# A new order of steps in the opening, attention 1 and the first MLP of a four-layer cross-attention kernel

**Trace summary.** One profiled execution on the slowest core, in us unless ns is written; L12 is line 12 of the kernel. 1 busy time (PEld: TensorE's weight loads), 2 busy tenths in 40 slices (PEclk: granted clock), 3 DMA queues, 4 the chain that ended last, 5 costly groups with the idle time before them and its releaser, 6 DMA issues.

```text
span 864.7 us, 18162 instructions
## 1 busy us (share of the span) xinstructions
PE 826.6 (96%) x6175; PEld 710.3 (82%) x6175; DVE 571.6 (66%) x1909; ACT 462.1 (53%) x1170; POOL 305.4 (35%) x380
## 2 busy tenths in 40 slices
PE   6989889999999999999999999999999999999898
PEld 5766668876666789999999999988999999998697
DVE  3758866667988775666666656865666665665664
ACT  3447753257878555545455455555555545454531
POOL 9247821137667342122222222343233232222210
PEclk9999989999999999999999999999999999999999
DMA  9500000001010011120120123201120121110001
GB/s 251 162 1 2 2 1 2 0 5 59 2 38 2 2 48 26 51 62 25 38 62 25 38 63 95 77 13 48 53 61 23 41 61 26 38 25 2 1 1 49
DMA packets 33577, 34.19 MB, mean 40 GB/s; under 512 B 3286, under 2 KB 32640, under 8 KB 33488
## 3 DMA queue, kind: packets, MB, share of 16 engines
q1 hardware_dynamic: 32144, 31.60, 12.2%
q0 software_dynamic: 1344, 1.44, 0.8%
HBM read 31.97 MB, written 1.05 MB: 38 GB/s over the span
## 4 chain that ended last, share of the span: by engine, by line
PE 71%; DVE 5%; POOL 2%; ACT 2%; issue 2%; ACTq 0%; DVEq 0%
PE bank L302 15%; PE bank L303 14%; PE bank L304 14%; PE bank L1459 6%; PE bank L1479 6%; PE bank L1465 3%; PE bank L1385 3%; PE bank L1375 2%; PE bank L1399 2%; POOL E L710 1%; PE bank L1350 1%; PE bank L1508 1%; PE bank L1510 1%; PE bank L1509 1%; PE bank L1230 1%
## 5 line engine op out<-in xcount | busy, mean ns | idle before, releaser
L758 POOL TENSOR_TENSOR E<-E,rs 128x256 f32<-128x256 f32 x128 | 78.8, 616 | 342.4 <-DVE rs L1193 342.2
L878 ACT ACTIVATE E<-bank,nm 128x129 f32<-128x129 f32 x256 | 92.0, 366 | 82.1 <-DVE nm L1187 81.2
L710 POOL TENSOR_TENSOR E<-E,nm 128x512 f32<-128x512 f32 x96 | 97.5, 1043 | 56.6 <-DVE nm L941 56.6
L767 ACT ACTIVATE PT<-bank 128x256 f32<-128x256 f32 (+1 forms) x130 | 50.3, 387 | 97.6 <-PE bank L1465 96.6
L941 DVE CUSTOM_DVE_ANT_0 E<-bank,mask 128x128 f32<-128x128 f32 x384 | 83.9, 284 | 7.9 <-PE bank L1375 6.3
L1193 DVE RECIPROCAL rs<-sum 128x2 f32<-128x2 f32 x128 | 20.8, 164 | 91.8 <-ACT E L878 91.8
L1459 PE MATMUL bank<-kT,qT 128*128 128x129 f32 x512 | 78.0, 276 | 1.6 <-ACT qT L869 0.5
L1479 PE MATMUL bank<-PT,v 128*128 128x128 f32 x512 | 78.0, 275 | 1.3 <-ACT PT L767 1.1
L302 PE MATMUL bank<-wo,ctxT 128*128 128x256 f32 x256 | 76.7, 299 | 2.0 <-DVE ctxT L1197 1.7
L1479 PEld LDWEIGHTS bank<-PT,v 128*128 128x128 f32 x512 | 72.0, 191 | 7.4 <-ACT PT L767 2.3
L302 PE MATMUL bank<-w_v,cT 128*128 128x256 f32 x256 | 77.4, 302 | 0.0
(11 more groups left out here) (270 smaller groups left out, 2315.8 us busy)
## 6 DMA issues: line engine op xcount, KB each, us to landing
wst_q<-in_L_xattn_wq_dram SPq DMA_DIRECT2D x16, 256.0 KB, 2.8
wst_k<-in_L_xattn_wk_dram SPq DMA_DIRECT2D x16, 256.0 KB, 3.5
wst_v<-in_L_xattn_wv_dram SPq DMA_DIRECT2D x16, 256.0 KB, 3.7
wo_st<-in_L_xattn_wo_dram SPq DMA_DIRECT2D x16, 256.0 KB, 4.3
v_row<-in_L_xattn_bv_dram SPq DMA_DIRECT2D x16, 128.0 KB, 3.5
bias_v_row<-in_L_xattn_bias_v_dram SPq DMA_DIRECT2D x16, 128.0 KB, 4.3
oz<-in_ctx_dram SPq DMA_DIRECT2D x2, 512.0 KB, 9.0
x_all<-in_x_dram SPq DMA_DIRECT2D x2, 512.0 KB, 12.0
```

What stands on the lines that cost most here:

```text
L710: nc.gpsimd.tensor_tensor(E[:, t % SLOTS], E[:, t % SLOTS], nm[:, t % SLOTS, :, None].broadcast_to([P, 4, P]), ALU.subtract).then_inc(S["s ...
L758: nc.gpsimd.tensor_tensor(e, e, rs3[:, G % EXPS, 0:nb, None].broadcast_to([P, nb, P]), ALU.mult).then_inc(N["P_ready"], 1)
L878: last = nc.scalar.activation(E3[:, G % EXPS, b, :], Sb[G % 2][:, b * T3:(b + 1) * T3], ACT.Exp, scale=SCALE3, bias=nm3[:, G % EXPS, b:b + ...
```

**Timings so far.**

| | before |
|---|---|
| median of 3 runs | 868.4 us (864.21 to 868.85) |
| profiled execution | 866.52 us, span 864.7 us |
| TensorE busy | 826.6 us (96%) |
| VectorE busy | 571.6 us (66%) |
| ScalarE busy | 462.1 us (53%) |
| GpSimd busy | 305.4 us (35%) |
| DMA | 34.19 MB, 40 GB/s over the span |
| granted TensorE clock | 0.99 over the span |

**Computes.**

```python
# layer 0
x = x + alpha * (softmax((x @ wq.T) @ (ctx @ wk.T).T / 16) @ (ctx @ wv.T)) @ wo.T
# layer 1
h = layer_norm(x) * ln1_w + ln1_b
q, k, v = heads(h @ q_w + q_b), heads(ctx @ k_w + k_b), heads(ctx @ v_w + v_b)
x = x + softmax(where(mask, q @ k.T / 4, lowest)) @ v @ cproj_w + cproj_b
y = layer_norm(x) * ln2_w + ln2_b
x = x + gelu(y @ fc_w + fc_b) @ proj_w + proj_b
# layer 2: grouped attention, residual, layer norm; layer 3: two attentions and an MLP
```

**Change tried.** Only the lists of steps change: no step is added or taken away, and no instruction's operation or size. In the opening's list the split `w` 5 goes from before `y1 (0, 1)` to behind `z1 (0, 1)`, the first scores `S (1, 0)` go ahead of `k1 (1, 0)` and `pv0 (1, 0)` with the split `w` 7 behind them, `m2 (0, 1)` and `n2 (0, 0)` go to where the last `T` and `PV` of attention 1 stand, `y2 (0, 1)` goes ahead of `U (1, 6)`, and the steps `k2 (0, 0)` and `k2 (0, 1)` spread among the last `T`, `PV`. In the MLP some `up` and `down` steps trade places. The lists of the joins between layers and of the ending have steps moved by one to several places; of these only the first lines are shown.

```diff
 
 OPENING = [
     ('c', 0, 0), ('c', 0, 1), ('M', 0, 0), ('x', 0, 0), ('x', 0, 1), ('q0', 0, 0), ('q0', 0, 1), ('wo', 0, 0), ('w', 0, 0), ('cols', 0, 0),
-    ('s0', 0, 0), ('V', 0, 0), ('k1', 0, 0), ('k1', 0, 1), ('w', 0, 1), ('p0', 0, 0), ('w', 0, 3), ('c', 1, 0), ('v0', 0, 0), ('v0', 0, 1),
-    ('mask', 0, 0), ('v1', 0, 0), ('x', 1, 0), ('v1', 0, 1), ('c', 1, 1), ('pv0', 0, 0), ('v1', 0, 2), ('v1', 0, 3), ('m1', 0, 0), ('pv0', 0, 1),
-    ('n1', 0, 0), ('x', 1, 1), ('m1', 0, 1), ('w', 0, 4), ('v0', 1, 0), ('v0', 1, 1), ('y1', 0, 0), ('w', 0, 5), ('y1', 0, 1), ('q0', 1, 0),
-    ('q0', 1, 1), ('z1', 0, 0), ('v1', 1, 0), ('z1', 0, 1), ('w', 0, 6), ('s0', 1, 0), ('q1', 0, 0), ('q1', 0, 1), ('w', 0, 7), ('v1', 1, 1),
-    ('p0', 1, 0), ('k1', 1, 0), ('pv0', 1, 0), ('X', 1, 0), ('S', 1, 0), ('v1', 1, 2), ('pv0', 1, 1), ('k1', 1, 1), ('S', 1, 1), ('X', 1, 1),
-    ('m1', 1, 0), ('n1', 1, 0), ('m1', 1, 1), ('S', 1, 2), ('S', 1, 3), ('T', 1, 0), ('T', 1, 1), ('PV', 1, 0), ('v1', 1, 3), ('X', 1, 2),
-    ('T', 1, 2), ('y1', 1, 0), ('y1', 1, 1), ('S', 1, 4), ('X', 1, 3), ('z1', 1, 0), ('z1', 1, 1), ('PV', 1, 1), ('O', 1, 0), ('T', 1, 3),
-    ('S', 1, 5), ('PV', 1, 2), ('U', 1, 0), ('S', 1, 6), ('X', 1, 4), ('X', 1, 5), ('q1', 1, 0), ('T', 1, 4), ('PV', 1, 3), ('S', 1, 7), ('O', 1, 1),
-    ('T', 1, 5), ('PV', 1, 4), ('U', 1, 1), ('X', 1, 6), ('S', 1, 8), ('X', 1, 7), ('q1', 1, 1), ('T', 1, 6), ('PV', 1, 5), ('S', 1, 9), ('O', 1, 2),
-    ('T', 1, 7), ('PV', 1, 6), ('U', 1, 2), ('X', 1, 8), ('w', 0, 2), ('PV', 1, 7), ('T', 1, 8), ('X', 1, 9), ('bias', 0, 0), ('S', 1, 10),
-    ('S', 1, 11), ('O', 1, 3), ('PV', 1, 8), ('X', 1, 10), ('U', 1, 3), ('T', 1, 9), ('S', 1, 12), ('X', 1, 11), ('T', 1, 10), ('bias', 1, 0),
-    ('ctx1', 0, 0), ('ctx1', 0, 1), ('S', 1, 13), ('PV', 1, 9), ('O', 1, 4), ('T', 1, 11), ('U', 1, 4), ('cols', 0, 1), ('PV', 1, 10), ('cols', 0, 2),
-    ('S', 1, 14), ('X', 1, 12), ('o1', 0, 0), ('X', 1, 13), ('T', 1, 12), ('PV', 1, 11), ('S', 1, 15), ('O', 1, 5), ('T', 1, 13), ('PV', 1, 12),
-    ('U', 1, 5), ('X', 1, 14), ('o1', 0, 1), ('m2', 0, 0), ('n2', 0, 0), ('X', 1, 15), ('T', 1, 14), ('O', 1, 6), ('PV', 1, 13), ('T', 1, 15),
-    ('PV', 1, 14), ('O', 1, 7), ('m2', 0, 1), ('U', 1, 6), ('y2', 0, 0), ('PV', 1, 15), ('k2', 0, 0), ('k2', 0, 1), ('y2', 0, 1), ('z2', 0, 0),
-    ('U', 1, 7), ('z2', 0, 1), ('k2', 1, 0), ('k2', 1, 1), ('ctx1', 1, 0), ('up', 0, 0), ('bias', 0, 1), ('up', 0, 1), ('ctx1', 1, 1), ('up', 0, 2),
-    ('down', 0, 0), ('o1', 1, 0), ('m2', 1, 0), ('up', 0, 3), ('down', 0, 1), ('o1', 1, 1), ('m2', 1, 1), ('y2', 1, 0), ('n2', 1, 0), ('up', 0, 4),
-    ('y2', 1, 1), ('bias', 1, 1), ('up', 0, 5), ('down', 0, 2), ('down', 0, 3), ('up', 0, 6), ('down', 0, 4), ('up', 0, 7), ('down', 0, 5),
-    ('z2', 1, 0), ('z2', 1, 1), ('down', 0, 6), ('down', 0, 7), ('add', 0, 0), ('up', 1, 0), ('x2', 0, 0), ('up', 1, 1), ('x2', 0, 1), ('down', 1, 0),
-    ('up', 1, 2), ('down', 1, 1), ('q2', 0, 0), ('up', 1, 3), ('up', 1, 4), ('bias', 0, 2)]
+    ('s0', 0, 0), ('V', 0, 0), ('k1', 0, 0), ('k1', 0, 1), ('w', 0, 1), ('p0', 0, 0), ('c', 1, 0), ('v0', 0, 0), ('w', 0, 3), ('v0', 0, 1),
+    ('v1', 0, 0), ('mask', 0, 0), ('x', 1, 0), ('v1', 0, 1), ('c', 1, 1), ('pv0', 0, 0), ('v1', 0, 2), ('v1', 0, 3), ('pv0', 0, 1), ('n1', 0, 0),
+    ('x', 1, 1), ('m1', 0, 0), ('w', 0, 4), ('m1', 0, 1), ('v0', 1, 0), ('v0', 1, 1), ('y1', 0, 0), ('y1', 0, 1), ('q0', 1, 0), ('q0', 1, 1),
+    ('z1', 0, 0), ('z1', 0, 1), ('w', 0, 5), ('w', 0, 6), ('v1', 1, 0), ('s0', 1, 0), ('q1', 0, 0), ('q1', 0, 1), ('v1', 1, 1), ('p0', 1, 0),
+    ('S', 1, 0), ('w', 0, 7), ('k1', 1, 0), ('pv0', 1, 0), ('S', 1, 1), ('v1', 1, 2), ('m1', 1, 0), ('X', 1, 0), ('T', 1, 0), ('pv0', 1, 1),
+    ('m1', 1, 1), ('X', 1, 1), ('k1', 1, 1), ('n1', 1, 0), ('S', 1, 2), ('S', 1, 3), ('T', 1, 1), ('y1', 1, 0), ('v1', 1, 3), ('X', 1, 2),
+    ('y1', 1, 1), ('PV', 1, 0), ('PV', 1, 1), ('T', 1, 2), ('S', 1, 4), ('X', 1, 3), ('z1', 1, 0), ('z1', 1, 1), ('O', 1, 0), ('S', 1, 5),
+    ('X', 1, 4), ('T', 1, 3), ('PV', 1, 2), ('U', 1, 0), ('S', 1, 6), ('X', 1, 5), ('T', 1, 4), ('q1', 1, 0), ('PV', 1, 3), ('S', 1, 7), ('O', 1, 1),
+    ('X', 1, 6), ('T', 1, 5), ('U', 1, 1), ('PV', 1, 4), ('S', 1, 8), ('T', 1, 6), ('S', 1, 9), ('O', 1, 2), ('PV', 1, 5), ('X', 1, 7), ('q1', 1, 1),
+    ('T', 1, 7), ('PV', 1, 6), ('U', 1, 2), ('w', 0, 2), ('PV', 1, 7), ('X', 1, 8), ('T', 1, 8), ('bias', 0, 0), ('X', 1, 9), ('O', 1, 3),
+    ('S', 1, 10), ('T', 1, 9), ('X', 1, 10), ('PV', 1, 8), ('S', 1, 11), ('U', 1, 3), ('T', 1, 10), ('X', 1, 11), ('S', 1, 12), ('S', 1, 13),
+    ('PV', 1, 9), ('O', 1, 4), ('ctx1', 0, 0), ('ctx1', 0, 1), ('bias', 1, 0), ('T', 1, 11), ('U', 1, 4), ('cols', 0, 1), ('PV', 1, 10),
+    ('cols', 0, 2), ('S', 1, 14), ('X', 1, 12), ('X', 1, 13), ('PV', 1, 11), ('S', 1, 15), ('O', 1, 5), ('T', 1, 12), ('o1', 0, 0), ('T', 1, 13),
+    ('PV', 1, 12), ('U', 1, 5), ('o1', 0, 1), ('m2', 0, 0), ('X', 1, 14), ('m2', 0, 1), ('n2', 0, 0), ('X', 1, 15), ('k2', 0, 0), ('T', 1, 14),
+    ('PV', 1, 13), ('O', 1, 6), ('y2', 0, 0), ('k2', 0, 1), ('PV', 1, 14), ('T', 1, 15), ('O', 1, 7), ('y2', 0, 1), ('U', 1, 6), ('PV', 1, 15),
+    ('bias', 0, 1), ('z2', 0, 0), ('U', 1, 7), ('z2', 0, 1), ('k2', 1, 0), ('k2', 1, 1), ('ctx1', 1, 0), ('ctx1', 1, 1), ('up', 0, 0), ('up', 0, 1),
+    ('up', 0, 2), ('down', 0, 0), ('up', 0, 3), ('down', 0, 1), ('o1', 1, 0), ('down', 0, 2), ('m2', 1, 0), ('o1', 1, 1), ('m2', 1, 1), ('up', 0, 4),
+    ('up', 0, 5), ('up', 0, 6), ('n2', 1, 0), ('down', 0, 3), ('y2', 1, 0), ('bias', 1, 1), ('down', 0, 4), ('y2', 1, 1), ('up', 0, 7),
+    ('down', 0, 5), ('z2', 1, 0), ('z2', 1, 1), ('down', 0, 6), ('add', 0, 0), ('down', 0, 7), ('up', 1, 0), ('x2', 0, 0), ('up', 1, 1), ('x2', 0, 1),
+    ('down', 1, 0), ('up', 1, 2), ('up', 1, 3), ('down', 1, 1), ('q2', 0, 0), ('up', 1, 4), ('bias', 0, 2)]
 
...
 JOIN_1 = [
-    ('PV', 2, 28), ('X', 2, 30), ('m4', 0, (0, 0)), ('m4', 0, (0, 1)), ('U', 2, 13), ('PV', 2, 29), ('X', 2, 31), ('T', 2, 30), ('v3', 0, 0),
...
+    ('PV', 2, 28), ('m4', 0, (0, 0)), ('m4', 0, (0, 1)), ('n4', 0, 0), ('U', 2, 13), ('X', 2, 30), ('PV', 2, 29), ('O', 2, 14), ('T', 2, 30),
...
 JOIN_2 = [
-    ('v3', 7, 3), ('S3', 7, (1, 1)), ('T3', 7, (0, 1)), ('P3', 7, (1, 1)), ('W3', 8, 2), ('q3', 7, (0, 1)), ('PV3', 7, (0, 1)), ('q3', 7, (1, 1)),
...
+    ('S3', 7, (1, 1)), ('v3', 7, 3), ('T3', 7, (0, 1)), ('P3', 7, (1, 1)), ('q3', 7, (0, 1)), ('W3', 8, 2), ('PV3', 7, (0, 1)), ('q3', 7, (1, 1)),
...
 ENDING = [
-    ('row3', 15, 0), ('S3', 14, (1, 2)), ('T3', 14, (0, 2)), ('P3', 14, (1, 2)), ('out3', 14, 0), ('PV3', 14, (0, 2)), ('out3', 14, 1),
...
+    ('row3', 15, 0), ('S3', 14, (1, 2)), ('out3', 14, 0), ('T3', 14, (0, 2)), ('P3', 14, (1, 2)), ('out3', 14, 1), ('PV3', 14, (0, 2)),
...
```

**After the run.** Run time went down by 1.4%.

The changed kernel takes 853.78 us (median of six, 853.19 to 854.27) against 866.4 us for the kernel before (six, 860.37 to 868.85): a ratio of 0.9857, with a 95% interval of 0.9827 to 0.9888. It is faster by 1.4%, about 12.6 us. Its executions lie within 1.1 us of one another, those of the kernel before within 8.5 us.

The account below looks back on a forecast made before the run. The prediction took TensorE to bound the kernel, through its waits where the lists change and the clock they cost. Its terms, 1.5 + 2.5 + 4 + 1 - 1 = 8 us, led to 860.5 us, range 854 to 867.

Parts of the forecast that it names:

- The joins and the ending: Lists between layers and at the kernel's end: the moved steps together gain 0.5 us, called a guess.
- The wait before the MLP: End of attention 1: moving moments and y2 forward cuts TensorE's 3.25 us idle to 0.7, a gain of 2.5 us.
- The 1 us set against the gain for new waits: Key copies among the last exponent transposes on ScalarE, and projections sharing one bank longer, cost 1 us.
- The wait beside the weight splits: At y1, 40 us: putting the second GpSimd split behind z1 takes 1.5 us off TensorE's 1.96 us wait.
- The clock: Behind both waits, low granted clock loses 1.7 and 3.5 us; some 4 us of 5.2 come back.
- The first scores ahead of the keys: Attention 1: scores ahead of the second half's keys start the softmax chain earlier, gaining 0.5 us, a guess.
- The rival that had the time rise to 873 us: Attention 1: split w7 and the single bank delay first softmaxes, dropping TensorE's clock; slower by over 0.5%, chance 0.06.

Follow-up runs that it names:

- front and block: The kernel before with the first 48 steps and the block from n2 (0, 0) to y2 (0, 1) as in the changed kernel; 858.73 us, ratio 0.9906.

**Why the prediction was right in its direction and wrong in its size.**

The forecast was 860.5 us with a range of 854 to 867, 8 us under the 868.4 us of three executions; the time is 853.78 us, just below the range and 12.6 us under the kernel before (866.4, the median of six). The main cause of the gain is shorter waits of TensorE, at the layer norm before the MLP and in the joins and the ending, together with clock that the kernel before lost in most executions. By parts: with the first 48 steps and the block before the MLP in the new order and all else old the kernel took 858.73 us against 868.02, 9.3 us less; with the whole opening new and the joins and the ending old 857.35 us against 866.74, 9.4 us less; with all new 853.78 us, 3.6 us less again. By kind: in the one execution of the kernel before that kept the clock at 1.00 it took 860.78 us against a median of 866.74, so about 6 us of its usual time is clock. The new opening with the old joins kept 1.00 in every execution, at 857.35 us, so at that clock the opening's order is worth 3.4 us, and the joins and the ending 3.6.

- **The joins and the ending were mis-sized, and this is the step that failed.** They had half a microsecond, called a guess. Put back as they were, they cost 3.6 us, and the waits of TensorE from 285 us on go from 6.5 to 10.2 us. In the traces the first join gives 1.6 us of it, the second 0.7 and the ending 1.3; which moved steps do it stays open. Those waits stood in the trace of before, several of about 1.1 us each (for the values' copy, for the turned rows, for the transposed probabilities); the forecast looked at two places and took the rest as small.
- **The wait before the MLP was read rightly.** The forecast had TensorE's 3.25 us come from y2 standing behind the key copies on VectorE. The block that puts the keys among the last transposes and products took, alone, 860.43 us against 866.74: 6.3 us. The forecast's 2.5 us for the wait fits the 2.7 us between the executions at 1.00 (860.78 and 858.04, one of each); by these two the rest is clock. The 1 us set against the gain for new waits hardly came: at the MLP's first product TensorE waits 1.41 us with the block alone and 0.97 us in the changed kernel, and had waited 1.01 us before.
- **The wait beside the weight splits was read rightly and priced wrongly.** The forecast gave 1.5 us to taking the second split away from y1. In the trace y1 fell from 5.43 to 3.41 us, and with the split put back it took 5.44 again. But so changed the kernel takes 854.17 us, only 0.4 us more, though TensorE's 1.96 us wait is back. The split does not vanish: behind z1 it makes the next split run beside a small instruction of layer 0's softmax, which takes 1.73 us in place of 0.17 and ends with it. The Trainium skill ("SBUF — State Buffer", section "SBUF: two separate sides") says that GpSimd and VectorE, the latter in a two-port mode or with two inputs from SBUF, share a pair of ports which the one that starts first holds for its whole instruction. The split started first (48.36 us, the small instruction 48.99) and the two ends, 50.70 and 50.72 us, agree with that; the mode of the small instruction no run shows.
- **The clock was sized too low.** The forecast counted two slow stretches, 5.2 us, and 4 us of it to come back. The profiled execution of before had four, 8.5 us by their clocks, of which the one at 18 us cost hardly any time (0.1 us); over 13 executions the median stood about 6 us above the one at 1.00. The first 48 steps (from the start to behind z1), put in alone, gave 3.9 us (864.1 against 868.02). With the block present as well, the executions at 1.00 are the same with and without them (857.86 and 858.04 against 858.04), so what they give is clock, as far as three executions tell.
- **The first scores ahead of the keys gave nothing.** The forecast had half a microsecond; with them back behind the keys the kernel takes 853.3 us. The rival that had the time rise to 873 us through the single bank and the split behind the first scores did not come about either; the forecast gave no working for that figure.
- **That the waits of the opening come out is partly luck.** The forecast had 1.5 + 2.5 + 0.5 - 1 = 3.5 us for them, and the runs show 3.4 us at a clock of 1.00. But the split gave 0.4 us in place of 1.5 and the scores nothing, and that the 1 us of new waits hardly came made up for it.

What stays open is why the first 48 steps keep the clock. The shorter wait at y1 is not needed for it, since the clock also stayed at 1.00 there with that wait put back into the changed kernel. It may be another order inside those steps; no run takes them apart further.

**What to carry to other kernels.**

When work that slows another engine is moved, look for what stands beside it in the new place: the collision moves along, and the time gained is what the second place costs less. List all waits of the bounding engine in every part that a change touches, also the many of one microsecond, before calling a part small. Where the time of one kernel spreads over several microseconds, compare executions at equal granted clock to tell what an order gains from what the clock gives back, and check at an instruction behind each fall whether it cost time: the one at 18 us cost 0.1 us.

**What the runs showed of the hardware that was not expected.**

The clock falls in some executions of the same kernel and not in others, and waits alone do not say where. The kernel before ran from 860.78 to 869.03 us in one comparison, at mean clocks from 1.00 to 0.99. A wait of 1.96 us beside the weight splits was followed by a fall that cost 1.7 us of clock in the kernel before, by 16 us at 0.57, 6.9 us, in the kernel with only the block changed, and by none in the changed kernel with the split put back. The wait of 1.99 us in the ending was followed by a fall to 0.72 in the changed kernel and by none in the one with the first scores put back. In the kernel before the stretch from 18 to 24 us fell to 0.72, in the changed one it stayed at 1.00, though the same instructions stand ahead of it up to 18 us. Two kernels with the changed order there fell to 0.72 as well (first scores put back; front and block). Why is not shown.

An instruction of VectorE on 128 x 4 numbers took 1.73 us in place of 0.17 beside one GpSimd instruction on 128 x 1024, ten times its length. The four normalisations on 128 x 256 went from 3.41 to 5.43 us with one more such neighbour.
